# Second layer norm: 1/std on VectorE from the bits of the variance, silus of units 4 to 7 moved between the normalisations

**Trace summary.** How to read it: one execution, slowest core, us unless ns; L and a number is a source line. 1 busy time by engine, 2 the same in 40 slices (tenths; PEclk the granted TensorE clock), 3 DMA queues, 4 the chain that set the end, 5 groups by cost and what they waited for, 6 DMA issues and landing times.

```text
span 709.0 us, 18405 instructions
## 1 busy us (share of the span) xinstructions
PE 501.9 (71%) x5427; PEld 410.1 (58%) x5428; DVE 530.3 (75%) x1216; ACT 512.3 (72%) x1145; POOL 330.0 (47%) x338
## 2 busy tenths in 40 slices
PE   1247889999997999999102373777676899999800
PEld 0135566777785888898001351555455788889700
DVE  3866979999984777677359768788987677767648
ACT  3995677888895767777268864789987776767535
POOL 2600000777771767677300411777740376867710
PEclk9998999999998999999655555799999999999955
DMA  8998000233313344333560460223223143433189
GB/s 223 338 275 189 1 1 1 61 106 113 114 49 62 80 86 85 85 77 70 130 167 1 45 76 19 83 82 93 92 64 61 35 77 87 80 84 85 48 208 265
DMA packets 134525, 69.13 MB, mean 97 GB/s; under 512 B 79194, under 2 KB 126368, under 8 KB 134464
## 3 DMA queue, kind: packets, MB, share of 16 engines
q1 hardware_dynamic: 114624, 47.28, 27.3%
q0 software_dynamic: 19840, 21.07, 12.6%
HBM read 30.93 MB, written 33.18 MB: 90 GB/s over the span
## 4 chain that ended last, share of the span: by engine, by line
PE 32%; DVE 25%; ACT 13%; issue 11%; POOL 11%; DMA 4%; SPq 2%; DVEq 1%; POOLq 0%; ACTq 0%
PE bank L1152 11%; PE bank L1151 10%; POOL sorted_rows L409 10%; PE bank L1153 9%; ACT tv L464 3%; ACT slots L473 3%; DVE ss L997 2%; DMA w<-experts_y 2%; DVE stats L730 2%; POOL experts_y L420 1%; ACT pt L620 1%; SPq L332 1%; DVE w L1118 1%; DVE x_sb L1125 1%; DVE pt L976 1%
## 5 line engine op out<-in xcount | busy, mean ns | idle before, releaser
L420 POOL DMA_INDIRECT experts_y<-prob,ids x156 | 171.1, 1097 | 111.5 <-DVE prob L1088 66.7
L409 POOL DMA_INDIRECT sorted_rows<-xn,pos x128 | 132.9, 1038 | 160.8 <-DVE pos L916 122.4
L620 ACT ACTIVATE pt<-bank,b 128x256 f32<-128x256 f32 x312 | 122.8, 475 | 60.8 <-PE bank L1153 41.5
L1151 PE MATMUL bank<-w,h 128*128 x624 | 121.8, 219 | 4.4 <-DVE h L1082 3.1
L1152 PE MATMUL bank<-w,h 128*128 x624 | 119.1, 219 | 0.1
L1153 PE MATMUL bank<-w,h 128*128 x624 | 119.0, 219 | 0.0
L1151 PE MATMUL bank<-xgt,w 128*128 128x256 f16 x312 | 85.7, 275 | 7.6 <-DMA ids<-sorted_rows 3.8
L1153 PE MATMUL bank<-xgt,w 128*128 128x256 f16 x312 | 85.8, 275 | 0.0
L1152 PE MATMUL bank<-xgt,w 128*128 128x256 f16 x312 | 85.8, 275 | 0.0
L1078 DVE CAST h<-pt 128x512 f16<-128x512 f32 x78 | 36.0, 461 | 51.9 <-ACT pt L620 51.9
L1151 PEld LDWEIGHTS bank<-w,h 128*128 128x128 f16 x624 | 60.7, 97 | 14.5 <-issue 11.4
(11 more groups left out here) (197 smaller groups left out, 1453.2 us busy)
## 6 DMA issues: line engine op xcount, KB each, us to landing
sorted_rows<-slots SPq DMA_DIRECT2D x2, 5031.0 KB, 31.9
w<-experts_y SPq DMA_DIRECT2D x16, 512.0 KB, 7.2
x_sb<-in_L_attn_x SPq DMA_DIRECT2D x8, 512.0 KB, 6.9
h<-in_L_ffn_w SPq DMA_DIRECT2D x16, 256.0 KB
h<-in_L_ffn_W SPq DMA_DIRECT2D x16, 256.0 KB, 3.0
out<-x_sb SPq DMA_DIRECT2D x16, 256.0 KB, 3.5
experts_y<-prob,ids POOLq DMA_INDIRECT x156
w<-in_L_ffn_w POOLq DMA_DIRECT2D x16, 128.0 KB, 24.3
```

Of the source, the lines that this page charges most:

```text
L409: g.indirect_dma_start(rows_d[l][:, :], bass.IndirectOffsetOnAxis(pos[:, t:t + 1], 0), xn16[:, t, :], None).then_inc(L[l][f"scat{t % 4}"], 16)
L420: g.indirect_dma_start(y_d[l][:, :], bass.IndirectOffsetOnAxis(ids[:, r, t:t + 1], 0), y_sb[:, s % 4, t, :], None, bounds_check=NT * P - 1 ...
L620: a.activation(h32[:, g, c * TS:c * TS + TS], bank[:, 2 + 2 * (r % 2) + g, c * TS:c * TS + TS], ACT.Gelu if l == 0 else ACT.Relu, bias=b1[ ...
L1151: pe.matmul(out, left(0), right(0), start=start, stop=False)
```

**Starting point.**

| | PE | VectorE (DVE) | ScalarE (ACT) | GpSimd (POOL) |
|---|---|---|---|---|
| busy us of the span | 501.9 | 530.3 | 512.3 | 330.0 |
| share of the span | 71% | 75% | 72% | 47% |

**Task.**

```python
def _layernorm(x, axis=-1, eps=1e-05):
    m = jnp.mean(x, axis=axis, keepdims=True)
    v = jnp.var(x, axis=axis, keepdims=True)
    return (x - m) / jnp.sqrt(v + eps)

x = L0_attn_x
xn = _layernorm(x, axis=-1)
s = _L0_attn_ref(xn, L0_attn_Wq, L0_attn_Wk, L0_attn_Wv)      # softmax attention, one head
g = _silu(_L0_ffn_ref(xn, ...))                               # 8 experts: 2 * y of the chosen one
x = x + s * g
xn = _layernorm(x, axis=-1)                                   # the second norm
s = _L1_attn_ref(xn, L1_attn_W_qkv)                           # linear attention, 16 heads
g = _silu(_L1_ffn_ref(xn, ...))                               # 8 experts, router softmax, top 1
x = x + s * g
```

**Change tried.** In the second norm VectorE takes 1/std from the bits of the variance with one integer step and three Newton steps, eleven small instructions for a pair with the shift. ScalarE does the silus of units 0 to 3 first, those of 4 and 5 after the normalisations of the first pair, those of 6 and 7 after those of the second, and loads the table with Ln and Exp at the end of the stage. The first norm is as before.

```diff
--- before.py
+++ after.py
@@ -11,6 +11,7 @@
 F16 = mybir.dt.float16
 I32 = mybir.dt.int32
 U32 = mybir.dt.uint32
+RSQRT_SEED = 0x5F3759DF
 
 
 def past(engine, sem, value):
@@ -187,6 +188,7 @@
         s_out = [sem(f"s_out{p}") for p in range(2)]
 
         NORM_STEPS = 5
+        NEWTON = 3
         BESIDE = 3
         assert 2 * BESIDE + E == NB - 2
 
@@ -478,22 +480,26 @@
 
                         if 2 * j + p < NU - 1:
                             normalised(2 * j + p, j, p)
-                    if within(j + 1, NJ):
+                    if l == 0 and within(j + 1, NJ):
                         inv_std(j + 1)
+                    if l == 1 and within(j + 2, NJ):
+                        for p in range(2):
+                            silu_of(2 * j + 4 + p)
                     if within(j - 1, NJ):
                         for p in range(2):
                             to_sbuf(2 * j - 2 + p, p)
 
-                if l == 1:
-                    for u in range(NU):
+                if l == 0:
+                    inv_std(0)
+                else:
+                    for u in range(4):
                         silu_of(u)
-                    nc.scalar.preload_act_table_set("natural_log_exp_and_others")
-                inv_std(0)
                 for j in range(NJ):
                     body(j)
                 for p in range(2):
                     to_sbuf(NU - 2 + p, p)
                 if l == 1:
+                    nc.scalar.preload_act_table_set("natural_log_exp_and_others")
                     act.wait_ge(S["under_top"], 2)
                     a.activation(lg[:], lg[:], ACT.Exp).then_inc(S["gate_e"], 1)
 
@@ -758,6 +764,28 @@
                     v.scalar_tensor_tensor(out=shift[:, j % 2, :], in0=nw_a[:], scalar=-0.5, in1=y,
                                            op0=ALU.mult, op1=ALU.mult).then_inc(S["rstd"], 1)
 
+                def rstd_from_bits(j):
+
+                    y, w = nw_y[:, j % 2, :], nw_w[:]
+                    first = (1 + 3 * NEWTON) * j
+                    past(dve, S["xn"], 2 * KU * (j - 1))
+                    dve.wait_ge(S["norm_step"], NORM_STEPS * (j + 1))
+
+                    v.tensor_scalar(y.bitcast(I32), nw_v[:].bitcast(I32), -0.5, float(RSQRT_SEED + 7 * 2 ** 22),
+                                    ALU.mult, ALU.add).then_inc(S["newton"], 1)
+                    for i in range(NEWTON):
+                        dve.wait_ge(S["newton"], first + 3 * i + 1)
+                        v.tensor_tensor(w, y, y, ALU.mult).then_inc(S["newton"], 1)
+                        dve.wait_ge(S["newton"], first + 3 * i + 2)
+                        v.scalar_tensor_tensor(out=w, in0=w, scalar=-0.5 / D, in1=nw_v[:], op0=ALU.mult, op1=ALU.mult
+                                               ).then_inc(S["newton"], 1)
+                        dve.wait_ge(S["newton"], first + 3 * i + 3)
+                        v.scalar_tensor_tensor(out=y, in0=w, scalar=1.5, in1=y, op0=ALU.add, op1=ALU.mult
+                                               ).then_inc(S["newton"], 1)
+                    dve.wait_ge(S["newton"], first + 3 * NEWTON + 1)
+                    v.scalar_tensor_tensor(out=shift[:, j % 2, :], in0=nw_a[:], scalar=-0.5, in1=y,
+                                           op0=ALU.mult, op1=ALU.mult).then_inc(S["rstd"], 1)
+
                 def normalised(u):
 
                     dve.wait_ge(S["rstd"], NJ)
@@ -788,10 +816,12 @@
                         for p in range(2):
                             statistics(2 * j + 2 + p)
                         variance(j + 1)
+                        if l == 1:
+                            rstd_from_bits(j + 1)
                     if j == NJ - 1:
                         normalised(NU - 1)
                     halves(2 * j, 0)
-                    if within(j + 1, NJ):
+                    if l == 0 and within(j + 1, NJ):
                         rstd(j + 1)
                     halves(2 * j + 1, 1)
 
@@ -803,7 +833,7 @@
                 for u in range(2):
                     statistics(u)
                 variance(0)
-                rstd(0)
+                (rstd, rstd_from_bits)[l](0)
                 for j in range(NJ):
                     body(j)
                 for part in choose(l, 0):
```

**Outcome.** The kernel now needs 0.88% less time.

The changed kernel takes 703.02 us (median of 4 runs, 702.35 to 703.9) against 710.74 before: the ratio of the runs is 0.9912, with a 95% interval of 0.9885 to 0.9938. The profiled execution took 703.42 us, and its span in the trace is 701.6.

A forecast was written before the change was run, and what follows sets the result against it. The prediction took VectorE to set the pace, starting late behind ScalarE's queue. Its terms, 6.2 - 5.1 + 4, gave about 5 us gained, hence 705.8 us, range 703.2 to 709.0.

The forecast's parts named there:

- 6.2 us gained at the start: Second norm, first pair: the first shift is ready at about 361.7 us instead of 367.9.
- 5.1 lost in three later chains of eleven steps: Second norm, three later pairs: each pays 1.7 us more on an otherwise full VectorE, 5.1 us together.
- 4 of 4.3 us of waits for logits recovered: Third and fourth rounds: ScalarE copies the transposes earlier, so some 4 of VectorE's 4.3 us of waits come back.
- The estimate of 2.3 us for eleven steps: New VectorE chain: dependent steps follow every 0.21 us, so eleven cost 2.3 us where three cost 0.6.
- the moved silus: Silus of units 4 to 7: they fall on ScalarE while it waits for VectorE, ahead of their use.
- The forecast's way to a slower end: Four silus hold ScalarE's normalisations and copies back, logit waits stay, stage ends about 3 us later: 714 us; chance slower 0.06.
- The last step of the forecast: Behind the stage the chain runs through computation, not a fixed transfer, so most of the gain reaches the end.
- The stage's sum: Second norm stage: 6.2 - 5.1 + 4, about 5 us gained.

**Why the prediction was right, and where its size was off.**

The time was forecast at 705.8 us, about 5 us faster, in a range of 703.2 to 709.0. It came out at 703.02, 0.2 us beyond the range's lower end, a gain of 7.7 us between the medians of the first session. Direction and mechanism were right; the size fell short by 2.8 us.

**The main cause.** In the second norm, 1/std of the first pair stood in ScalarE's queue behind three silus whose data landed at 362.28 us, and behind a table load. VectorE had the variance at 359.24 and waited 7.87 us. With 1/std on VectorE, the first shift is ready 2.30 us after the variance and no longer 8.46. When that wait alone was put back, with all the work on ScalarE still removed, the kernel took 707.81 us and the stage 65.88; the same kernel without the wait took 702.69 us and 60.00. One wait is worth 5.1 us of time and 5.9 us of stage.

**The terms of the sum.** The forecast was 6.2 us gained at the start, 5.1 lost in three later chains of eleven steps, and 4 of 4.3 us of waits for logits recovered. The traces let each be read, by how far a point lies behind the first variance, before and after (a round is one pass of VectorE's loop over the four pairs):

| point on VectorE | before, us | after, us | lead |
|---|---|---|---|
| first shift | 8.46 | 2.30 | 6.16 |
| first multiply of the second round | 20.19 | 15.84 | 4.35 |
| first multiply of the third round | 34.46 | 29.78 | 4.68 |
| VectorE's own normalisation, fourth round | 48.72 | 43.83 | 4.89 |
| Exp of the gates (ScalarE) | 65.14 | 60.19 | 4.95 |

The start gave 6.16. The second pair's chain took 1.81 of it. After that each later chain's cost and the waits that vanish (0.63 + 1.54 us in each of the third and fourth round) come out within half a microsecond of each other, so the lead grows a little to 4.95. Worked out from the leads, the three chains cost about 1.8, 1.8 and 2.0 us, 5.6 in all where 5.1 was forecast, and the waits gave back all 4.34 us where 4 was; the two misses nearly cancel. The estimate of 2.3 us for eleven steps was met at the first pair (2.30 us; 0.21 us from step to step); at the later ones it was 2.31, 2.37 and 2.63 us. That the steps lie on the path was shown by leaving six of them out per pair: the stage fell by 3.78 us, three pairs' worth (1.26 us each), while the third pair's share turned into a wait of 1.33 us for logits.

**What was not needed.** The forecast put the moved silus where ScalarE waits and gave them no price, and they have none: with all eight first again the kernel took 702.69 us, and the stage 60.00 us against 60.19. The reason given holds for the first two alone, behind which ScalarE waits 2.03 us; behind the second two the copies of the transposes follow at once, and yet VectorE finds the logits ready. The forecast's way to a slower end, in which the silus hold ScalarE's copies back and the waits for logits stay, did come about, but in another kernel: with the silus moved and 1/std still on ScalarE, the four extra table loads of 1.28 us and the silus between the normalisations brought waits of 5.63 and 1.54 us for logits, and the time stayed at 708.89 us, a ratio of 1.0005 to the kernel before.

**Where the size was off.** The last step of the forecast was that most of the stage's gain reaches the end; it counted nothing outside the stage. The stage's sum was right to 0.2 us (5.1 forecast, 4.95 measured), so the 2.8 us lie outside it. Of the 7.4 us between the first two spans, 1.91 were there before the change acted, and a second trace of the kernel before, which reached the same point at 357.34 us and not 359.24, shows that the change did not bring them. From the Exp of the gates to the end of the span the kernel before took 284.6 us in both its traces, the changed one 284.1 and 281.3, and four variants traced beside them 281.8 to 283.8. Two traces of one program differ there by 2.8 us, and the kernel with 1/std left on ScalarE is among the shortest with 281.8. Whole times scatter as well: 25 runs of the kernel before lie between 705.6 and 712.74 us. The interval of the measured ratio, 0.9885 to 0.9938, stands for a gain of 4.4 to 8.2 us, and the stage's 4.95 us lies within it. A small second effect outside the stage is neither shown nor ruled out: with all eight silus first the kernel gained 6.7 us of time and 5.1 of stage, and with the wait put back 1.6 us of time although its stage was 0.74 us longer, the last with an interval that includes no difference. No run here separates such an effect from scatter, and it stays open.

**What to carry to other kernels.**

When a small scalar step sits on another engine, read what stands ahead of it in that engine's queue, not its own cost: here 0.7 us of Ln, Exp and Square waited for a load that the step doesn't need. Eight more small instructions for each pair on VectorE, the fuller engine, were cheaper in all than three on ScalarE, because at the first pair they waited for nothing (6.16 us gained). At the three later pairs they cost some 1.3 us more than the waits that they removed (5.6 against 4.34); a kernel that uses them at the first pair alone was not tried. Freeing the order alone wasn't enough where it made ScalarE change tables between the normalisations, four times at 1.28 us; look for a form of the computation that stays within the table in use, or needs none.

**What the runs showed of the hardware.**

Where the first layer's experts begin, TensorE's granted clock was 0.53 of full speed over 6 us in one execution, near its lower level of 1.2 GHz, and 0.84, a mixture of that and 2.4 GHz, in another of the same program, after 51 and 52 matmuls in the 8 us before. The first store of the experts' results was issued at 227.63 and 225.91 us, and 1.72 of the 1.90 us between the two executions are there already. That the clock made the difference is not shown: in the second trace of the changed kernel it was 1.00 over the same 6 us, and that store was issued at 225.71 us, only 0.20 us before the one at 0.84. For a gain of this size, a duration between two events of the stage measures better than the whole span: the two pairs of traces give 4.95 and 4.93 us for the stage, and 7.4 and 8.4 us for the span.
